# First layer's edge loop: the transposed one-hot made by ScalarE from a broadcast row, and three banks for the broadcast product

**Profiler page.** How to read it: one execution, slowest core, us unless ns; L and a number is a source line. 1 busy time by engine, 2 the same in 40 slices (tenths; PEclk the granted TensorE clock), 3 DMA queues, 4 the chain that set the end, 5 groups by cost and what they waited for, 6 DMA issues and landing times. The chain is left out here.

```text
span 8129.9 us, 142469 instructions
## 1 busy us (share of the span) xinstructions
PE 6503.0 (80%) x32672; PEld 4191.7 (52%) x32672; DVE 4795.3 (59%) x12407; ACT 3086.4 (38%) x6909; POOL 4719.2 (58%) x5520
## 2 busy tenths in 40 slices
PE   4888885699999999999966666666888876887886
PEld 4777784355555555555535555553333333555554
DVE  7333332588888888888867777773010011555553
ACT  3333331233333333333316666663000000555553
POOL 2777775177777777777718888883000000777773
PEclk8655556699999999999975555556999977899996
DMA  5222226232232332232304444446777756555555
GB/s 171 45 45 45 45 45 38 76 87 85 84 87 85 85 87 84 86 87 84 86 18 127 142 141 141 142 141 250 286 282 290 290 126 140 135 136 133 134 135 69
DMA packets 1110313, 974.10 MB, mean 120 GB/s; under 512 B 472217, under 2 KB 995754, under 8 KB 1088609
## 3 DMA queue, kind: packets, MB, share of 16 engines
q1 hardware_dynamic: 774683, 665.54, 26.3%
q0 software_dynamic: 122880, 258.93, 13.2%
q10 hardware_dynamic: 212678, 48.78, 3.3%
HBM read 715.81 MB, written 256.22 MB: 120 GB/s over the span
## 5 line engine op out<-in xcount | busy, mean ns | idle before, releaser
L1885 POOL DMA_INDIRECT kgate_ns<-kgat_nodes,kgate_idx x880 | 858.4, 975 | 1605.8 <-DVE kgate_idx L1972 1334.1
L958 POOL DMA_INDIRECT gate_glr<-gat_gl,gate_idx x880 | 1053.7, 1197 | 236.7 <-issue 220.9
L626 POOL DMA_INDIRECT edge_records<-place_rec,place_placei x800 | 951.0, 1189 | 307.3 <-issue 305.2
L1307 POOL TENSOR_SCALAR adj_wd<-iota,adj_scalars 128x128 f32<-128x128 f32 x1056 | 1011.9, 967 | 126.2 <-PE adj_ps L1381 125.4
L1160 DVE CUSTOM_DVE_ANT_0 gate_junk<-gate_b,gate_mask 128x512 bf16<-128x512 f32 x1320 | 875.6, 689 | 129.4 <-PE gate_b L1050 128.9
L1525 PE MATMUL prop_ps<-prop_ab,prop_g 128*64 128x512 f32 (+1 forms) x3500 | 755.1, 572 | 155.8 <-DMA prop_ab<-adjacency 148.9
L1055 PE MATMUL gate_a<-gate_msg,gate_oh 128*128 128x390 f32 x1760 | 711.7, 506 | 114.0 <-DVE gate_msg L1149 114.0
L1365 DVE SCALAR_TENSOR_TENSOR adj_sum<-adj_sum,carry,adj_ps 128x256 f32<-128x256 f32 x1408 | 672.9, 478 | 143.5 <-PE adj_ps L1381 1.9
L1381 PE MATMUL adj_ps<-adj_os,adj_wd 128*128 128x128 f32 x2816 | 708.4, 433 | 0.0
L1042 PE MATMUL gate_s<-gate_oht,gate_grb 128*128 128x512 f32 x1320 | 676.7, 594 | 0.0
L1381 PEld LDWEIGHTS adj_ps<-adj_os,adj_wd 128*128 128x128 f32 x2816 | 641.3, 332 | 0.0
(11 more groups left out here) (324 smaller groups left out, 12348.7 us busy)
## 6 DMA issues: line engine op xcount, KB each, us to landing
prop_ab<-adjacency SPq DMA_DIRECT2D x169, 1600.0 KB, 8.4
adjacency<-adj_sum SPq DMA_DIRECT2D x1056, 128.0 KB, 1.9
kgate_dlrow<-kgate_dst_by_tile SPq DMA_DIRECT2D x220, 256.0 KB
adjacency<-adj_sum ACTq DMA_DIRECT2D x352, 128.0 KB, 1.8
gate_grb<-gat_gr SPq DMA_DIRECT2D x220, 192.0 KB
sagee_rows<-adjacency SPq DMA_DIRECT2D x25, 1600.0 KB, 15.0
edge_records<-empty SPq DMA_DIRECT2D x1, 30192.0 KB, 104.8
kgate_er<-edge_records SPq DMA_DIRECT2D x220, 128.0 KB
```

What stands on the lines that cost most here:

```text
L626: nc.gpsimd.indirect_dma_start(out=rec_dram, out_offset=bass.IndirectOffsetOnAxis(ap=placei[:, u, j:j + 1], axis=0), in_=rec[:, u, j, :], ...
L958: nc.gpsimd.indirect_dma_start(out=glr[:, u, j, :], out_offset=None, in_=gl_dram, in_offset=bass.IndirectOffsetOnAxis(ap=idx[:, u, j:j + 1 ...
L1307: ins = nc.gpsimd.tensor_scalar(wd[:, u, j, :], iota[:], scal[:, u % 2, j, 0:1], scal[:, u % 2, j, 1:2], ALU.is_equal, ALU.mult)
L1885: nc.gpsimd.indirect_dma_start(out=ns[:, u, j, 0:2 * F], out_offset=None, in_=nd_dram, in_offset=bass.IndirectOffsetOnAxis(ap=idx[:, u, j: ...
```

**Old kernel.**

- time, median of 3 runs: 8123.33 us (8121.65 to 8125.29)
- the profiled execution's own time / its span: 8131.71 us / 8129.9 us
- TensorE busy, matmuls: 6503.0 us (80%)
- GpSimd busy: 4719.2 us (58%)
- VectorE busy: 4795.3 us (59%)
- ScalarE busy: 3086.4 us (38%)
- the 220 maxima of six passes (L1160): 875.6 us busy, 129.4 us idle ahead of them
- mean granted clock of TensorE: 0.806

**Task.**

```python
gl = (x @ W_l).reshape(n, H, F_OUT)
gr = (x @ W_r).reshape(n, H, F_OUT)
s = leaky_relu(gl[src] + gr[dst], 0.2)
e = einsum('ehf,hf->eh', s, att)
m = segment_max(e, dst)
p = exp(e - m[dst])
alpha = p / (segment_sum(p, dst)[dst] + 1e-16)
out = segment_sum(alpha[:, :, None] * gl[src], dst)
out = selu(out.mean(axis=1) + bias)
```

**Patch.** ScalarE no longer copies a transposed one-hot out of a bank. The destination names, stored by tile in device memory ahead of the layer (`store_by_tile`, which ran in the last layer before), are loaded per group as one row of 512 broadcast to 128 partitions (`dlrow`, two buffers). ScalarE squares the difference from its own partition's number (`apart`), takes Relu(1 - square) as `oht`, and makes `mask` from `oht`. The transposes and their bank are gone; the bank goes to `ps_b`, which now has three. The broadcasts of heads 0, 1 and 2 stand ahead of the sums, that of head 3 behind the second sum, of 4 behind the third and of 5 behind the fourth.

```diff
--- before.py
+++ after.py
@@ -113,6 +113,7 @@
         rec_dram = c.dram("edge_records", [NT * P, REC])
         a_dram = c.dram("adjacency", [2, (NB + 1) * P * NB, P])
         key_dram = c.dram("key_table", [NKEY, KV])
+        dl_dram = c.dram("dst_by_tile", [NT, P])
 
         s_iota, s_const = S("iota_ready"), S("const_ready")
         with nc.Block() as block:
@@ -137,6 +138,7 @@
         xs, h = c.sb("xs", [P, NB, F]), c.sb("h", [P, NB, F])
         load_and_tabulate(nc, locals())
         layernorm_relu(nc, "norm0_", xs, h)
+        store_by_tile(nc, locals(), dl_dram)
         gat(nc, locals(), xs, h, w["L0"])
         layernorm_relu(nc, "norm1_", xs, h)
         ssgc(nc, locals(), xs, h, w["L1"])
@@ -872,7 +874,9 @@
         grb = q.sb("grb", [P, 4, HF])
         oh = q.sb("oh", [P, 4, GT, P])
         oht = q.sb("oht", [P, 4, GE])
+        apart = q.sb("apart", [P, GE])
         mask = q.sb("mask", [P, 4, GE], BF16)
+        dlrow = q.sb("dlrow", [P, 2, GE])
         fifth = q.sb("fifth", [P, 3, GE])
         lr = q.sb("lr", [P, 2, 3, GE])
         attr = q.sb("attr", [P, 3, 32])
@@ -882,7 +886,7 @@
         selh = q.sb("selh", [R, H], BF16)
         c1, d1, c2 = q.sb("c1", [R, GE], BF16), q.sb("d1", [R, GE]), q.sb("c2", [R, GE], BF16)
         parts = q.sb("parts", [R, 2, GE], BF16)
-        junk = q.sb("junk", [P, 2, GE], BF16)
+        junk = q.sb("junk", [P, 3, GE], BF16)
         nmx = q.sb("nmx", [P, H])
         nmn = q.sb("nmn", [P, 2, H])
         drop = q.sb("drop", [P, 2, H])
@@ -890,20 +894,20 @@
         em = q.sb("em", [P, 2, GT, H])
         msg = q.sb("msg", [P, 2, GT, H, HW])
         ps_s = q.ps("s", [P, 3, GE])
-        ps_t = q.ps("t", [P, GE])
         ps_r = q.ps("r", [P, GE])
-        ps_b = q.ps("b", [P, 2, GE])
+        ps_b = q.ps("b", [P, 3, GE])
         ps_a = q.ps("a", [P, GE])
         EO = GE - GT * H
-        (s_setup, s_idx, s_oh, s_turned, s_oht, s_mask, s_s, s_fifth, s_lr, s_rows, s_c1, s_d1, s_c2, s_parts, s_bc,
+        (s_setup, s_idx, s_oh, s_apart, s_oht, s_mask, s_s, s_fifth, s_lr, s_rows, s_c1, s_d1, s_c2, s_parts, s_bc,
          s_max, s_new, s_drop, s_kept, s_scl, s_scaled, s_e, s_em, s_p, s_msg, s_agg, s_flush) = (
              S("gate_" + n) for n in (
-                 "setup", "idx", "onehot", "turned", "oht", "mask", "s", "fifth", "lrelu", "rows", "part1", "rest1",
+                 "setup", "idx", "onehot", "apart", "oht", "mask", "s", "fifth", "lrelu", "rows", "part1", "rest1",
                  "part2", "parts", "broadcast", "max", "newmax", "drop", "kept", "scale", "scaled", "scores", "less",
                  "weights", "messages", "sums", "flushed"))
         s_gl = [S(f"gate_gl{u}") for u in range(4)]
-        s_go, s_go2 = S("gate_go"), S("gate_go2")
+        s_go, s_go2, s_go3 = S("gate_go"), S("gate_go2"), S("gate_go3")
         s_gr = [S(f"gate_gr{u}") for u in range(4)]
+        s_dl = [S(f"gate_dl{u}") for u in range(2)]
 
         with nc.Block() as block:
             @block.vector
@@ -937,6 +941,12 @@
                     if live(i):
                         if later(i, 4):
                             sp.wait_ge(s_s, i * 3 - 9)
+                            sp.sem_inc(s_go3, 1)
+                        if later(i, 2):
+                            sp.wait_ge(s_apart, i - 1)
+                        sp.sem_inc(s_go3, 1)
+                        rows = k["dl_dram"][bass.ds(i * GT, GT), :].rearrange("t p -> (t p)").rearrange("(o e) -> o e", o=1)
+                        sp.dma_start(dlrow[:, u % 2, :], rows.to_broadcast([P, GE])).then_inc(s_dl[u % 2], 16)
                         blk = sp.value_load(gblk[:, bass.ds(i, 1)], min_val=0, max_val=NB - 1)
                         sp.dma_start(grb[:, u, :], gr_dram[bass.ds(blk * P, P), :]).then_inc(s_gr[u], 16)
                 pipeline(sp, body, NG)
@@ -977,11 +987,20 @@
             @block.scalar
             def _(act):
                 def turned(n, u):
-                    act.wait_ge(s_turned, n + 1)
+                    if isinstance(n, int):
+                        act.wait_ge(s_dl[u % 2], 16 * (n // 2 + 1))
+                    else:
+                        act.wait_ge(s_dl[u % 2], (n - u % 2) * 8 + 16)
+                    nc.scalar.activation(apart[:], dlrow[:, u % 2, :], ACT.Square, scale=-1.0,
+                                         bias=part[:]).then_inc(s_apart, 1)
+                    act.wait_ge(s_apart, n + 1)
                     if later(n, 4):
                         act.wait_ge(s_e, n - 3)
-                    nc.scalar.copy(oht[:, u, :], ps_t[:]).then_inc(s_oht, 1)
-                    nc.scalar.activation(mask[:, u, :], ps_t[:], ACT.Identity, bias=negbig[:],
+                    nc.scalar.activation(oht[:, u, :], apart[:], ACT.Relu, bias=1.0, scale=-1.0).then_inc(s_oht, 1)
+                    act.wait_ge(s_oht, n + 1)
+                    if later(n, 4):
+                        act.wait_ge(s_max, (n - 3) * H)
+                    nc.scalar.activation(mask[:, u, :], oht[:, u, :], ACT.Identity, bias=negbig[:],
                                          scale=BIG).then_inc(s_mask, 1)
 
                 def body(i, u):
@@ -1022,14 +1041,6 @@
 
             @block.tensor
             def _(pe):
-                def turn(n, u):
-                    pe.wait_ge(s_oh, n + 1)
-                    if later(n, 1):
-                        pe.wait_ge(s_mask, n)
-                    for j in range(GT):
-                        mm = nc.tensor.transpose(ps_t[:, j * P:(j + 1) * P], oh[:, u, j, :], ident[:])
-                    mm.then_inc(s_turned, 1)
-
                 def body(i, u):
                     n, m = i - 1, i - 2
 
@@ -1045,9 +1056,9 @@
                     def heads(which):
                         if live(n):
                             for hd in which:
-                                if later(n, 1) or hd >= 2:
-                                    pe.wait_ge(s_max, n * H + hd - 1)
-                                nc.tensor.matmul(ps_b[:, hd % 2, :], sel[:, hd, :], parts[:, (u - 1) % 2, :], start=True,
+                                if later(n, 1) or hd >= 3:
+                                    pe.wait_ge(s_max, n * H + hd - 2)
+                                nc.tensor.matmul(ps_b[:, hd % 3, :], sel[:, hd, :], parts[:, (u - 1) % 2, :], start=True,
                                                  stop=True).then_inc(s_bc, 1)
 
                     def sums_of(j):
@@ -1092,19 +1103,17 @@
                         s_of(2)
                     if live(n):
                         pe.wait_ge(s_parts, n + 1)
-                    heads((0, 1))
-                    if live(i + 1):
-                        turn(i + 1, (u + 1) % 4)
+                    heads((0, 1, 2))
                     if live(m):
                         pe.wait_ge(s_msg, m + 1)
+                        pe.wait_ge(s_oh, m + 1)
                     sums_of(0)
                     sums_of(1)
-                    heads((2,))
+                    heads((3,))
                     sums_of(2)
-                    heads((3,))
+                    heads((4,))
                     sums_of(3)
-                    heads((4, 5))
-                turn(0, 0)
+                    heads((5,))
                 pipeline(pe, body, NG + 1)
 
             @block.vector
@@ -1157,7 +1166,7 @@
                         for hd in range(H):
                             dve.wait_ge(s_bc, n * H + hd + 1)
                             dve.sem_inc(s_go2, 1)
-                            nc.vector.tensor_tensor_reduce(junk[:, hd % 2, :], ps_b[:, hd % 2, :],
+                            nc.vector.tensor_tensor_reduce(junk[:, hd % 3, :], ps_b[:, hd % 3, :],
                                                            mask[:, (u - 1) % 4, :], -1.0, 3.0e38, ALU.add, ALU.min,
                                                            nmx[:, hd:hd + 1]).then_inc(s_max, 1)
                         dve.wait_ge(s_max, n * H + H)
@@ -1799,7 +1808,7 @@
     with ExitStack() as st:
         q = Ctx(nc, st, "kgate_")
         ht_dram = q.dram("turned_nodes", [NB, F, P])
-        dl_dram = q.dram("dst_by_tile", [NT, P])
+        dl_dram = k["dl_dram"]
         with ExitStack() as prep:
             hdT_all = Ctx(nc, prep, "kgate_").sb("hdT_all", [F, NP])
             turn_nodes(nc, "kgat_nd_", nd[:, :, 0:F], hdT_all, ident)
@@ -1810,7 +1819,6 @@
                     sp.dma_start(ht_dram.rearrange("b f p -> f b p"),
                                  hdT_all[:].rearrange("f (b p) -> f b p", p=P)).then_inc(s_ht, 16)
                     sp.wait_ge(s_ht, 16)
-        store_by_tile(nc, k, dl_dram)
 
         warm_in = q.sb("warm_in", [P, GE], BF16)
         s_warm = S("kgate_warm")
```

**Forecast.** The edge loop was taken as bound by TensorE and VectorE, both nearly full; third bank and new order give 0.65 us x 220 = 143 us, transposes nothing, so 8123 becomes 7980 us, 8 times in 10 between 7930 and 8057.

**Outcome.** New time over old: 1.0066, so slower.

The changed kernel takes 8165.62 us in the median (8158.13 to 8191.15, 5 runs) against 8121.65 for the kernel before: a ratio of 1.0066, 95% interval 1.0045 to 1.0088. The prediction was 7980 us, with a range of 7930 to 8057.

A forecast was written before the change was run, and what follows sets the result against it.

The forecast's parts named there:

- TensorE and VectorE are both nearly full at a granted clock of 1.00: First layer's edge loop, 220 iterations of 512 edges: TensorE 472.5 and VectorE 440.4 us busy out of 500.
- the four transposes on TensorE are worth nothing: Edge loop: removing their 0.60 us mostly lengthens TensorE's 0.59 us wait for VectorE's messages, so nothing was counted.
- the third bank takes away VectorE's waits between the maxima: VectorE's six max passes: first to sixth start 3.90 us, 3.05 at a pitch of 0.61; at most 0.85 us lost.
- 0.65 us per iteration, 143 us in all: Gain taken from third bank and new order over 220 iterations, 8123 to 7980; bounds 0.3 and 0.88 us.
- The shift of 0.55 us expected for that product: TensorE's next product (L1066), behind the last two heads, starts at 2520.14 and should come about 0.55 us earlier.
- nothing else binds at the new pace: Edge loop: GpSimd 361 us busy of 500, DMA engines 0.30, load asked two iterations ahead; no cost counted.
- The way to the other side: 256 KB broadcast load precedes the gathers, rows land 3 us later, TensorE loses 0.5 us net: 8235 us; slower 0.05.

**Why the prediction was wrong.**

**What happened.** The change made the kernel slower by 0.66% (8165.62 us) because rows that GpSimd gathers came too late for the quicker loop: TensorE waited 0.66 us for them in a mean iteration (111.5 us over 170 of them, between 1700 and 3700 us), where before it had not waited in that stretch. With the gathers issued ahead of the one-hots and all else as changed, this wait was gone and the kernel took 8037.70 us, 1.1% less than before. The changed loop's stage took 2623.7 us by the trace, the one with early gathers 2461.8 and the old one 2569.0: a gain of 107 us, or 0.49 us per iteration, and a loss of 162 us, or 0.74, on top of it. Most of the loss is the wait; the rest is a hold-up the other way. In 17 of 170 iterations GpSimd, late with its gathers, ran its multiplication of the accumulator during VectorE's message product, which then took 2.75 to 3.13 us instead of 1.76 (0.13 us in a mean iteration).

**Two causes, and a loss only with both.** The first is a meeting of GpSimd and VectorE. A gather that starts while VectorE multiplies the messages, with both operands in SBUF, ends only 0.82 us after the product. Before, this was the fourth gather of a group, caught late (2515.17 to 2516.97, the product ending at 2516.15), and cost it 0.8 us. At the new pace it was often the third (78 of 169 groups), caught for instance 0.13 us into the product: 2.45 us instead of 0.95, and the fourth was issued only behind it. With the factor read from a bank, so that the product had one operand in SBUF (the messages are then not weighted by the softmax), no gather took over 1.07 us, the wait was 7.0 us instead of 111.5, and the kernel took 8041.91 us. The Trainium skill, "SBUF — State Buffer", in the section on SBUF's two separate sides, states that a VectorE operation with two SBUF inputs and a GpSimd operation that reads SBUF exclude each other for a whole instruction; the trace agrees, 2.45 against 0.95 us, and so do the one-hots where they stand under the product (1.84 us under it, 0.60 beside it). The second cause is the broadcast load's 256 KB. In the iteration with that gather of 2.45 us its packets moved between 2517 and 2520.5 us of the trace and those of the last two gathers between 2518 and 2521.5. With the row loaded to one partition only, 2 KB instead of 256, the rows landed 0.8 us sooner where TensorE waited for them, the wait was 55.6 us and the time 8085.99 us. With 512 KB it was 8393.33, about half of which increase was longer waits; TensorE's granted clock was lower too, 0.97 instead of 1.00. So taking away the first cause alone all but removed the wait, taking away the second alone halved it, and either was enough to make the kernel faster than before.

**Step by step.**

- *That TensorE and VectorE are both nearly full at a granted clock of 1.00.* Right for the kernel before (473 and 440 us of 500); the clock was 1.00 in the same window after the change too.
- *That the four transposes on TensorE are worth nothing.* Right, as far as the old order shows it: with ScalarE's one-hot but the old banks and order, an iteration took 11.54 us against 11.52, and 0.46 of the 0.60 us came back as a longer wait for the messages (165.5 instead of 85.7 us over 174 iterations).
- *That the third bank takes away VectorE's waits between the maxima.* Right as a mechanism: 104.5 us of idle time ahead of them became 32.8, and the first pass to the sixth 3.27 us instead of 3.90. At most 0.85 us was said to be lost there; 0.62 us came back.
- *0.65 us per iteration, 143 us in all.* Too much: 0.49 us, with the rows in time (11.52 us became 11.04). The iteration followed TensorE's side. Its product for the attention scores stood 3.48 us behind the first pass (2520.14 less 2516.66) and in an iteration without late rows now 3.01 (2508.89 less 2505.88), which is 0.47 us; from there to the next message product it was 5.65 us before and 5.64 after. The shift of 0.55 us expected for that product was the better measure, and 0.65 leaned towards what VectorE gains.
- *That nothing else binds at the new pace.* This step failed. The load was judged by its share of the DMA engines (0.30) and by being asked for early, and GpSimd by its busy share (361 of 500 us). Neither says when the last gather of a group lands against when TensorE wants it. That distance was there to read: the fourth gather ended at 2516.97 and TensorE took the rows at 2521.13, 4.16 us later, with no wait (4.16 in three of four groups, 4.48 in the fourth). In a good iteration of the changed kernel, one of 10.93 us, it is 3.70 us (2509.88 less 2506.18), as the loop is quicker. A third gather caught at the start of the product takes away another 1.25 (the fourth then ends 3.83 us after the product's start instead of 2.58) and leaves 2.45. Where TensorE waited, it started 3.11 us after the end of the fourth gather without the load, 3.92 with it and 4.83 with two (medians). Against 2.45 that makes waits of 0.66, 1.47 and 2.38 us; their means were 0.62, 1.34 and 2.36.
- *The way to the other side.* I named late rows behind the broadcast load, which is the right way but one of its two halves: it also took the meeting of gather and product, and the chance of a slower kernel was put at 0.05. The rows were put 3 us later; one load made them 0.8 us later. TensorE's net loss was put at 0.5 us an iteration, which from 8123 makes 8233 us and not the 8235 given; over the loop it was 0.25 (54.7 us over 220).

**What stays open.** With the old order and banks the kernel is still 0.32% slower (8146.72 us), though its loop's stage is only 7.2 us longer. In every changed kernel the building of the adjacency tables, which the diff does not touch, takes 1350 to 1352 us instead of 1331.5, and the stages behind it some 10 to 20 us less. One part of the latter is the table of destination names, which is now stored ahead of the first layer: the loop begins 5.5 us later, and the last attention, which no longer stores it, takes 9.6 us less. Why the adjacency tables take longer stays open. In the changed kernel all that is outside the loop comes to 4.8 us. There is one trace of the kernel before, and no run was made on this.

**What to carry to other kernels.**

Before a loop is made shorter, measure for each load the distance from where it was issued to where it is wanted, and compare it with the landing time; an engine with a low busy share can still be the one that issues too late. When GpSimd issues gathers, look where they fall against VectorE's operations with two SBUF operands: issue them before the work on GpSimd that nobody waits for yet (here the one-hots, wanted two iterations later once the transposes were gone), and look for the other direction as well, a VectorE operation that stands behind one of GpSimd's. A load that costs nothing at one pace can cost at the next, so test a change that both frees time and adds traffic in its parts.

**What the runs showed of the hardware.**

- A gather of 128 rows occupied GpSimd for 0.95 us alone (1.06 for the first of four); started during a VectorE product of two SBUF operands it ended 0.82 us behind the product, up to 2.53 us in all. So did all 173 before and 107 of 112 in the changed kernel; the other five began within 0.04 us of the product's start and took 0.95. With one operand from PSUM, the product took the same 1.76 us and the gather 0.95. The longest gathers were the same with 88 and with 107 GB/s moving (2.52 and 2.53 us), so this is not traffic.
- It goes the other way too. In 17 of 170 iterations of the changed kernel GpSimd's last gather was still running when the product began, its multiplication of two SBUF operands followed at once, and the product ended 1.62 to 1.63 us behind that multiplication: up to 3.13 us instead of 1.76.
- Each 256 KB broadcast load that ran with the last gather put its landing off by 0.8 to 0.9 us where TensorE waited for it (3.11, 3.92, 4.83 us), at a DMA share of only 0.31 to 0.43. At the old pace, over all groups, one such load moved the last packet from 1.98 to 3.15 us after the gather's end. The Trainium skill, "DMA: Bandwidth & Descriptors", section "SWDGE vs HWDGE vs iDMA", says that each DMA engine goes round its queues in turn; this fits with a gather that shares the engines with a load from another queue, and the runs show no more than the added time.
- A wait of this kind mostly alternated: behind 63 of 97 iterations of 11.8 us and more came a short one. An iteration of 12.33 us, whose rows came late, gave GpSimd the time to catch up: in the next, of 10.93 us, all gathers began ahead of the product.
